# Two recurrence layers on eight cores: whole sequences against two halves of 256 tokens in one event list

## The edit

Each recurrence layer is worked in two halves of 256 tokens, so there are four units: (layer, half). The timeline gives every event of every unit a time by constants (a start and a stretch for each unit), and sorts all events of both layers into one list; a unit's lead or back can stand between another unit's scans. The states at the end of a first half are copied to a carry buffer and start the scans of the second half. Four rows go through one k product (128 x 4 x 256), and each row has a 256-token scan. Weight slots grow from 4 to 6, one of them in the place of a context buffer; the products Wo, fWk, fWr and fWv load their weights once for each half. The head norm's square root, reciprocal and transpose are done once for each unit in place of once for each tile. ScalarE does the norm's scale (Identity with scale and bias) in place of VectorE; GpSimd multiplies v by the bonus, from a copy in SBUF; the sum xa + sx * (...) of the key's mix, which VectorE did, is done on GpSimd as for the others. SiLU and sigmoid are built from Tanh, with one VectorE operation for SiLU. The low ranks are one tile used by row groups, not four zero-padded ones.

```diff
-NREC = CT * RS
-SLOTS = 12
-READ_LAG = 8
-WSLOTS = 4
+UNITS = [(item, r) for item in range(NL) for r in range(2)]
+NRING, RING0 = 3, 5
+HALF = L // 2
+QUADS = RS // 4
+RUNS = 5
+WSLOTS = 6
...
+LEAD_AT = {(0, 0): -5.74, (0, 1): 51.41, (1, 0): 260.8, (1, 1): 383.11}
+LEAD_STRETCH = {(0, 0): 0.52, (0, 1): 1.82, (1, 0): 0.93, (1, 1): 1.69}
+BEAT = {(0, 0): 20.92, (0, 1): 29.35, (1, 0): 15.35, (1, 1): 22.22}
+SCAN_AT = {(0, 0): 82.83, (0, 1): 169.24, (1, 0): 308.98, (1, 1): 453.76}
+BACK_STRETCH = {(0, 0): 1.31, (0, 1): 1.1, (1, 0): 3.0, (1, 1): 6.47}
+TAIL = 13.9
...
 def timeline():
     events = []
-    for item in range(ITEMS):
-        events += lead_units(item) + scan_events(item) + back_units(item)
-    return events
+    for u in UNITS:
+        events += lead_events(u, LEAD_AT[u], LEAD_STRETCH[u])
+        for g in range(CT):
+            events += scan_events(u, g, SCAN_AT[u] + g * BEAT[u])
+        end = SCAN_AT[u] + (CT - 1 + TILE_WHEN["var"]) * BEAT[u] + 0.5
+        events += tail_events(u, end) + back_events(u, end + TAIL, BACK_STRETCH[u])
+    events += at_pace(*LATE_WHEN, [("gemm", FIRST, w, m) for w in (W_LK, W_LV) for m in range(CT)])
+    return [e for _, e in sorted(events, key=lambda x: x[0])]
...
-DVE_MIXES = (KEY,)
+DVE_MIXES = ()
...
# VectorE
-                    dve_.tensor_tensor(
-                        spread, spread,
-                        key[:, g, :].unsqueeze(1).broadcast_to([P, 2, L]), ALU.mult).then_inc(sem["kv_ready"], 1)
...
-                dve_.tensor_tensor_scan(S[:, T % SLOTS, 1:L + 1], decay_[:, g % DECAYS, :], bank[pair % 2 * 2 + T % 2],
-                                        s0[:, g, j:j + 1], ALU.mult, ALU.add).then_inc(sem["state_ready"], 1)
+                k = key[:, g, columns(u[1])].unsqueeze(1).broadcast_to([P, 4, HALF])
+                dve_.tensor_tensor(spread_, spread_, k, ALU.mult).then_inc(sem["kv_ready"], 1)
...
+                    if u[1]:
+                        dve_.wait_ge(sem["carried"], counts("carried", (u[0], 0), g, r))
+                    last = quad_before(u, g, r, RUNS)
+                    if last:
+                        dve_.wait_ge(sem["collect_mm"], counts("collect_mm", *collected(*last)))
...
+                for b in range(2):
+                    slot = run(u, g, r).start + 2 * p + b
+                    reached = dve_.tensor_tensor_scan(S[:, slot, 1:], decay_[:, g, columns(u[1])], fanned(r, p)[:, b * HALF:(b + 1) * HALF],
+                                                      begins(u, g, r)[:, p, b:b + 1], ALU.mult, ALU.add)
+                reached.then_inc(sem["state_ready"], 1)
...
-                    dve_.tensor_tensor(value[:, g, :], bank[5 + counts.tile[tile] % 3], value[:, g, :],
-                                       ALU.mult).then_inc(sem["ring_dve"], 1)
...
-                scaled = dve_.tensor_scalar(xn[:, m, :], xw[:, m, :], mv[:, m, 0:1], nstd[:, 1, m:m + 1], ALU.subtract, ALU.mult)
...
+                elif w == W_G:
+                    dve_.wait_ge(sem["tanh_ready"], counts("tanh_ready", *e))
+                    x = gate[:, m, columns(u[1])]
+                    out = dve_.scalar_tensor_tensor(x, x, 1.0, ps[:, 0:HALF], ALU.add, ALU.mult)
...
# ScalarE
+                scaled = act_.activation(xn[:, m, :], xw[:, row, :], ACT.Identity, scale=nstd[:, 1, row:row + 1], bias=nstd[:, 2, row:row + 1])
...
+                act_.activation(begins((u[0], 1), g, r), S[:, run(u, g, r), HALF].rearrange("p (a b) -> p a b", a=2), ACT.Copy).then_inc(sem["carried"], 1)
...
# GpSimd
-                pool_.tensor_tensor(S[:, T % SLOTS, 0:L], S[:, T % SLOTS, 0:L], recept[:, g, :],
-                                    ALU.mult).then_inc(sem["rS_ready"], 1)
+                states = S[:, first:first + 2, 0:HALF]
+                pool_.tensor_tensor(states, states, recept[:, g, columns(u[1])].unsqueeze(1).broadcast_to([P, 2, HALF]),
+                                    ALU.mult).then_inc(sem["weighed"], 1)
...
+                v = value[:, g, columns(u[1])]
+                pool_.tensor_tensor(v, v, coefs[:, :], ALU.mult).then_inc(sem["bonus_ready"], 1)
...
# layer three
-            vl = own("l3_v", [P, KT - LT, C])
+        vl = w_tile(of_context, ring, VALUES_SLOT)
```

More of the change, by code:

```diff
@@ L521, in gemm_units @@
[L521 to L541, removed]
@@ L544, in beside_units @@
[L544 to L556, removed]
@@ new lines @@
+TILE_WHEN = {W_V: -0.91, "split": -0.4, W_K: -0.36, W_R: -0.46, "bonus": -0.7, "rk": -0.4, "coef": 0.14, W_G: 0.26,
+             "add_y": 1.35, "centre": 1.51, "gate_w": 1.52, "weigh_y": 1.7, "var": 1.59}
+QUAD_WHEN = {"begin": -0.46, "fan": -0.29, "times": 0.02, "scan0": 0.4, "scan1": 0.94, "weigh0": 0.74, "weigh1": 0.75,
+             "carry": 4.13, "collect": 2.54}
+TAIL_WHEN = {"root": 0.23, "newton": 5.58, "turn_r": 7.47, "spread": (7.66, 0.1), "gated": (8.21, 0)}
+BACK_WHEN = {W_O: (1.74, 4.22), "norm": 6.11, ("mix", W_FR): (13.99, 0.97), ("mix", W_FK): (14.71, 2.47), W_FR: (24.0, 3.75),
+             W_FK: (34.2, 2.2), W_FV: (47.92, 2.02)}
@@ new lines, with norm_events, lead_events @@
+LATE_WHEN = (42.22, 4.59)
+def norm_events(where, u, t):
+    units = {"stats": HT, "rsqrt": 2, "scale": HT, "turn": CT}
+    return [x for kind, n in units.items() for x in at_pace(t + NORM_WHEN[kind][0], NORM_WHEN[kind][1], [(where, u, kind, i) for i in range(n)])]
+def lead_events(u, t, stretch):
+    units = {"xx": [("xx", u, c) for c in range(CT)], "lora": [("lora", u, 0), ("lora", u, 1)], "rank": [("rank", u)],
+             "decay": [("decay", u, c) for c in range(CT)], **{f: [("mix", u, f, c) for c in range(CT)] for f in range(NF)}}
+    events = norm_events("front", u, 0) + [x for kind, es in units.items() for x in at_pace(*LEAD_WHEN[kind], es)]
+    return [(t + at * stretch, e) for at, e in events]
@@ new lines, in scan_events @@
+def scan_events(u, g, t):
+    beat = BEAT[u]
+    events = [(t + at * beat, ("gemm", u, kind, g) if kind in (W_V, W_K, W_R, W_G) else (kind, u, g))
+              for kind, at in TILE_WHEN.items() if kind != "bonus" or u[1] == 0]
+    for r in range(QUADS):
+        for kind, at in QUAD_WHEN.items():
+            e = (kind, u, g, r) if kind[-1] not in "01" else (kind[:-1], u, g, r, int(kind[-1]))
+            if kind == "carry" and u[1] or kind == "collect" and r % 2 == 0:
+                continue
+            events.append((t + (r + at) * beat / QUADS, e))
+    return events
@@ new lines, in tail_events, with back_events @@
+def tail_events(u, t):
+    events = [(t + TAIL_WHEN[kind], (kind, u)) for kind in ("root", "newton", "turn_r")]
+    for kind in ("spread", "gated"):
+        events += at_pace(t + TAIL_WHEN[kind][0], TAIL_WHEN[kind][1], [(kind, u, g) for g in range(CT)])
+    return events
+def back_events(u, t, stretch):
+    events = norm_events("back", u, BACK_WHEN["norm"])
+    for w in (W_O, W_FR, W_FK, W_FV):
+        events += at_pace(*BACK_WHEN[w], [("gemm", u, w, m) for m in range(tiles_of(w))])
+    for w in (W_FR, W_FK):
+        events += at_pace(*BACK_WHEN["mix", w], [("ffn_mix", u, w, c) for c in range(CT)])
+    return [(t + at * stretch, e) for at, e in events]
@@ L627 @@
 class Counts:
     def __init__(self, events):
-        self.n, self.at, self.tile, self.tiles, self.weights, self.weight = {}, {}, {}, [], [], {}
+        self.n, self.at, self.tile, self.tiles = {}, {}, {}, []
         for e in events:
             kind = e[2] if e[0] in ("back", "front") else e[0]
[L634 to L648, removed]
+            for signal in SIGNALS.get(kind, ()):
+                self.count(signal, *e[1:] if kind != "turn" else e)
+            if kind == "rsqrt":
@@ L649, in __init__ @@
                 self.count(("norm_variance", "norm_rstd")[e[3]], *e[:2])
-            elif kind == "scale" and e[3] == LAST:
+            elif kind == "scale" and e[3] == HT - 1:
                 self.count("norm_scaled", *e[:2])
@@ L653, in __init__ @@
                 self.count("mix_ready", *e[:-1])
[L654 removed]
+            if kind in ON_RING:
                 self.tile[e] = len(self.tiles)
@@ L657, in __init__ @@
                 self.count("ring_mm", *e)
[L658 to L661, removed]
+                self.count("ring_dve" if taker(e) == DVE_TAKES else "ring_act", *e)
             if kind == "mix":
                 self.count(mixer(e[2]), *e)
[L664 to L679, removed]
+            elif kind == "gemm" and e[2] == W_FK:
+                self.count("squared", *e)
+            elif kind == "gemm" and e[2] == W_FV:
+                self.count("x_ready", *e)
+            elif kind == "gemm" and e[2] in (W_G, W_FR):
+                self.count("tanh_ready", *e)
     def count(self, signal, *step):
@@ new lines, in now, with past, y_bank, quad @@
+        def now(c, r):
+            return xa[:, c, r, 1:]
+        def past(c, r):
+            return xa[:, c, r, 0:HALF]
+        def y_bank(u, g):
+            return bank[4][:, 0:HALF]
+        def quad(u, g, r):
```

(153 more changed lines are left out.)

750 lines of the change are left out of this document (382 added, 368 removed).

## What the kernel has to compute

```python
def recurrence_layer(x, state, ...):
    xa = ln(x)                                   # norm, "front"
    sx = shift(xa, first=state[1]) - xa          # token before, minus this one
    t = tanh((xa + sx * maa_x) @ maa_w1)         # five low ranks of 32
    xw, xk, xv, xr, xg = (xa + sx * (maa_f + t_f @ maa_w2_f) for f in "wkvrg")
    w = exp(-exp(time_decay + tanh(xw @ decay_w1) @ decay_w2))
    r, k, v, g = xr @ Wr.T, xk @ Wk.T, xv @ Wv.T, silu(xg @ Wg.T)
    def step(s, (k_l, v_l, w_l, r_l)):           # s is 16 x 16 for each head
        a = k_l[..., :, None] * v_l[..., None, :]
        return a + w_l[..., None] * s, einsum('bhs,bhst->bht', r_l, faaaa * a + s)
    y = scan(step, s0, (k, v, w, r))             # over 512 tokens
    y = normalise_each_head(y) * gn_w + gn_b
    x = x + (y * g) @ Wo.T
    xc = ln(x); sxc = shift(xc, first=state[0]) - xc      # norm, "back"
    kk = square(relu((xc + sxc * fmaa_k) @ fWk.T))
    return x + sigmoid((xc + sxc * fmaa_r) @ fWr.T) * (kk @ fWv.T)
```

## Where the time went without the edit

| | before |
|---|---|
| median of 3 runs | 1034.49 us (1033.07 to 1041.7) |
| profiled execution, own time | 1032.69 us |
| its span, slowest core | 1031.4 us |
| granted TensorE clock of the cores | 0.870 to 0.876 |
| PE (TensorE) busy | 867.2 us, 84% |
| DVE (VectorE) busy | 611.4 us, 59% |
| ACT (ScalarE) busy | 325.0 us, 32% |
| POOL (GpSimd) busy | 307.3 us, 30% |

### One profiled run, no edit

The page is one execution under the profiler, slowest core; times in us unless marked ns, Lnnn a source line. Parts: engine busy times, 40 slices in busy tenths (PEclk is TensorE's granted clock), DMA queues, the critical chain, the costliest instruction groups (busy, mean ns, idle before and its releaser), DMA issues. The chain is left out here.

```text
span 1031.4 us, 10357 instructions; the slowest of 8 cores (1022.4 to 1031.4 us)
## 1 busy us (share of the span) xinstructions
PE 867.2 (84%) x3648; PEld 417.4 (40%) x3648; DVE 611.4 (59%) x1022; ACT 325.0 (32%) x697; POOL 307.3 (30%) x271
## 2 busy tenths in 40 slices
PE   4888989939888878699998798977769799888798
PEld 2455555413333332344433233332334434434486
DVE  2488888554489889432243789888240254766432
ACT  1498988212112331112021123221012113334242
POOL 0011000143457465212243556556021101232000
PEclk9899999969889796599999879775679898998899
DMA  6463000050000041022210000201012340000120
GB/s 201 92 154 82 2 1 1 1 183 23 0 1 0 1 163 41 1 79 82 82 42 0 0 1 1 88 36 40 1 41 69 92 157 1 2 1 2 62 85 38
DMA packets 12180, 50.14 MB, mean 49 GB/s; under 512 B 2432, under 2 KB 4736, under 8 KB 7424
## 3 DMA queue, kind: packets, MB, share of 16 engines
q1 hardware_dynamic: 11552, 46.31, 14.5%
q10 hardware_dynamic: 576, 3.16, 1.0%
HBM read 46.98 MB, written 2.49 MB: 48 GB/s over the span
## 5 line engine op out<-in xcount | busy, mean ns | idle before, releaser
L1231 POOL TENSOR_TENSOR rw_S<-rw_S,rw_recept 128x512 f32<-128x512 f32 x128 | 149.2, 1178 | 115.7 <-DVE rw_S L958 90.2
L879 PE MATMUL psum<-rw_xm,weights 128*128 128x512 f32 x320 | 168.1, 679 | 10.8 <-POOL rw_xm L1271 6.0
L958 DVE TENSOR_TENSOR_SCAN rw_S<-rw_decay,rw_s,psum 128x512 f32<-128x512 f32 x128 | 158.4, 1269 | 2.3
L879 PEld LDWEIGHTS psum<-rw_xm,weights 128*128 128x128 f32 x320 | 68.5, 220 | 107.2 <-issue 105.0
L453 ACT ACTIVATE l_p<-l_nz,l_nmax 128x512 f32<-128x512 f32 x128 | 91.3, 716 | 28.2 <-DVE l_nmax L398 27.9
L271 PE MATMUL psum<-ident,l_p 128*128 128x128 f32 x512 | 81.6, 284 | 14.7 <-ACT l_pT L445 13.4
L952 DVE TENSOR_TENSOR psum<-psum,rw_key 128x1024 f32<-128x1024 f32 x64 | 77.7, 1214 | 25.3 <-PE psum L802 25.3
L802 PE MATMUL psum<-rw_value_parts,pick 32*128 32x512 f32 x256 | 51.1, 509 | 43.7 <-DVE rw_S L958 43.7
L398 DVE CUSTOM_DVE_ANT_0 l_nz<-psum,l_mask 128x512 f32<-128x512 f32 x128 | 82.8, 683 | 4.4 <-PE psum L280 3.8
L271 PEld LDWEIGHTS psum<-ident,l_p 128*128 128x128 f32 x512 | 61.2, 144 | 53.9 <-ACT l_pT L445 32.6
L1730 DVE CUSTOM_DVE_ANT_0 l_nz<-psum,l_mb 128x512 f32<-128x512 f32 x64 | 41.3, 687 | 48.2 <-PE psum L1549 48.0
(11 more groups left out here) (224 smaller groups left out, 1329.7 us busy)
## 6 DMA issues: line engine op xcount, KB each, us to landing
weights<-in_rw_w SPq DMA_DIRECT2D x16, 1024.0 KB, 5.9
l_m<-in_l_m SPq DMA_DIRECT2D x4, 1024.0 KB, 16.5
l_m<-in_l_m SPq DMA_DIRECT2D x8, 512.0 KB, 3.7
weights<-in_l_wk SPq DMA_DIRECT2D x2, 1024.0 KB, 6.3
weights<-in_l_wv SPq DMA_DIRECT2D x2, 1024.0 KB, 5.3
q_parts<-l_parts SPq DMA_DIRECT2D x4, 384.0 KB, 2.8
l_qs<-q_parts SPq DMA_DIRECT2D x4, 384.0 KB, 4.6
l_cT<-in_cT ACTq DMA_DIRECT2D x1, 1024.0 KB, 5.6
```

What stands on the lines that cost most here:

```text
L879: mm = pe_.matmul(ps, weight[:, k, m * P:(m + 1) * P], x[:, k, :], start=k == 0, stop=k == CT - 1)
L958: dve_.tensor_tensor_scan(S[:, T % SLOTS, 1:L + 1], decay_[:, g % DECAYS, :], bank[pair % 2 * 2 + T % 2], s0[:, g, j:j + 1], ALU.mult, ALU ...
L1231: pool_.tensor_tensor(S[:, T % SLOTS, 0:L], S[:, T % SLOTS, 0:L], recept[:, g, :], ALU.mult).then_inc(sem["rS_ready"], 1)
```

## On the chip

Change in run time: -4.3%.

The changed kernel takes 994.57 us (median of 4 runs, 989.48 to 999.69) against 1038.1 us in the runs beside it. The ratio is 0.957, 95% interval 0.947 to 0.967: faster by 3.3 to 5.3%, some 45 us. Faster was right and 994.6 lies in the range of 925 to 1015, but the gain was 60% of the 75 us forecast. In some runs a lower granted clock on one die made the time 1 to 10% longer; the times and ratios given here leave such runs out.

The account below looks back on a forecast made before the run. No engine bounds all of the 550 us recurrence stage; VectorE and TensorE take turns. VectorE work 365 + idle 70 + stalls 40 = 475 us instead of 550, so 1034.5 - 75, about 960 us, 80% range 925 to 1015.

Parts of the forecast that it names:

- two loads of different engines: Recurrence stage: VectorE's 348 us and TensorE's 378 us at full clock hardly overlap within 550 us; overlapping them is the gain.
- the recurrence stage ends at 756 us and lasts 550: The stage the change acts on was taken as 206 to 756 us, 550 of the kernel's 1031 us.
- VectorE would have 365 us after 348: Recurrence stage: VectorE's work with extra scans and cut operations added and three operations moved off, about 365 us.
- The 128 extra scans: Recurrence stage on VectorE: cutting in two adds 128 scans, estimated to cost 19 us.
- the three moved operations: Off VectorE: norm scale (5.7 us), bonus product (5.4 us) and the sum of the key's mix (5.5 us).
- 70 us of idle VectorE: Estimated VectorE idle time in the parts not covered by overlap, from half the 74 us lead and non-scan stretches.
- the uncovered stretches: First half's lead, last half's end and lead of layer two's second half: 70 us of idle VectorE estimated there.
- 40 us in stalls: Recurrence stage: 40 us estimated for stalls between engines that walk one list.
- the sum could be made on VectorE's time: Recurrence stage: VectorE work 365 + idle 70 + stalls 40 = 475 us instead of 550.
- the moves off VectorE: Norm scale, bonus product and key's mix sum leave VectorE; GpSimd takes on some 20 us above 252.
- The way to the other side: Shared product banks: late evictions stall scans 1 us at 64 quads, 50 us more idle; about 1060 us; slower 0.10.

## Review

### Why the prediction was right in direction and too large

The main cause of the measured gain is the overlap of one half's leads and backs with another half's scans. With every other edit kept but the halves worked one after another, the kernel took 1143.3 us, 11% more than before; with the halves of a layer overlapped but not the layers, 1050.5 us; with all of it, 994.6 us. In the recurrence stage of the traces the cut costs 107 us even with the cheaper parts in place (605.5 to 712.3), overlap returns 153 (to 559.5), and the 46 us between them are the gain.

- That two loads of different engines hardly overlapped, and that laying them over each other was the gain: right. Before, VectorE was busy 130 of 146 us in the scans and 47 of 148 us between the layers. After, three halves scan in a stretch of 282 us with VectorE busy 232 and TensorE 257. The Trainium skill has this as advice ("Perfetto Trace Analysis", section "Optimization Strategy"): where the most contended engine changes over time, interleaving those regimes may help. The runs agree, and they show the price: interleaving inside a layer alone left the kernel 1.8% slower than before (interval 1.1 to 2.4%), because the cut that makes it possible has to be paid first.
- That the recurrence stage ends at 756 us and lasts 550: wrong. The last addition of the second layer ends at about 811 us, so the stage lasted 605 us. The 55 us left out hold the last back, where VectorE idles 44 us. It hid a part of the gain: the last back takes 62 us for half the tokens instead of 92.
- That VectorE would have 365 us after 348, in the stage to 756 us: the increase was forecast as 17 us and was 6 (358 to 364 over the whole stage). The 128 extra scans cost 14 us, not 19, and putting the three moved operations back cost 26 us where 17 were credited. GpSimd was to take on 20 us and took on 35 (266 to 301 us of the 559.5).
- That 70 us of idle VectorE would be left in the uncovered stretches and 40 us in stalls: this is the step that failed. VectorE idles 195 us of the changed stage (559.5 - 364). Of these, 132 lie in the first lead (63), the last half's lead (22) and the last back (47), and 63 inside the scan stretches. Less the 44 us in the part that the stage's wrong end left out, 151 us stand against 110. VectorE's work in the same part is 353 us against 365, which gives some of it back: 504 us, and not 475, for the stage as the forecast had cut it. The first lead alone was put at half of its old length, 37 us, and takes 90. It now holds both of layer three's context products (28 us), which stood between the layers before, and the second half's low ranks, and TensorE sets its length. With three quarters of those context products left out, the first scan started 19 us earlier and the stage was 21 us shorter.
- That the sum could be made on VectorE's time: only in part. It sets the pace in the scans of the first layer's halves. There, with half of the r and gate products left out, 11 us less TensorE work moved the 116th scan by 0.2 us and came back as a lower clock (0.90 against 0.95) and idle time. In the last half's scans, where TensorE is busy 70 of 73 us, the same cut gave 5 us, and 8 us less VectorE work gave 0.7. In the first lead TensorE sets the time. Over the whole stage 33 us less VectorE work (half of each product with k left out) gave 14 to 16 us and 27 us less TensorE work gave 8 to 11, so neither is the bound alone.
- That the moves off VectorE matter: right, and they are the smaller part. With norm scale, bonus product and key sum put back, VectorE had 26 us more and the stage was 14 us longer on the shortest core and 20 us by the median of the eight.
- The granted clock was given no term. It rose from 0.83 to 0.89 over the stage, and the time that TensorE lost to its lower level fell from 76 to 43 us, the largest single item of the gain. Idle time fell by 27 us, and 14 us of extra work went against it.
- The way to the other side, about 1060 us from halves that stall each other over three shared product banks and leave TensorE at the lower clock: it did not come about. The changed kernel shares these banks and gained. Times of that size came from the cut without enough overlap, 1050 us and 1143 us.

What stays open: how the 107 us of the cut split between longer chains and more instructions is known only from the count of TensorE (73 us idle, 19 us clock, 15 us more work), and they hold for the one order inside each half that was run. Whole sequences with the cheaper parts alone were not run. Nor were the tanh forms of SiLU and sigmoid and the single head norm for each unit tried apart.

### What to carry to other kernels

Cutting a stage in two so that its parts can overlap must first repay what the cut costs. A lead or back that is a chain of dependent small steps is hardly shorter for half the data: with the halves worked one after another, a back and a lead took 106 us for half the tokens against about 120 for all of them before. Price the cut by the chain and not by the data, and look for overlap across layers too. And when a stage alternates between two engines, count each stretch by the engine that paces it: 20 us of TensorE work taken out of the first lead gave 21 us, 11 us taken out of the first 116 scans gave nothing, and 6 us taken out of the last half's scans gave 5.

### What the runs showed of the hardware

Taking work off TensorE can lower its clock. With half of the r and gate products left out of the changed kernel, TensorE had 11 us less work in the first 156 us of scans. There the granted clock fell from 0.95 to 0.90, a mean over stretches at the two levels of 1.2 and 2.4 GHz, on all eight cores alike, and the 116th scan ended at the same time to 0.2 us. Where a VectorE product was halved instead, the same scans took 148 us, TensorE was busy 94% of them instead of 91, and the clock was 0.98.

Some VectorE operations on SBUF are not steady while GpSimd works. With the three moved operations put back on VectorE, a sum of 128 x 256 with both inputs in SBUF took 424 ns where no GpSimd operation ran beside it, up to 1307 ns (median of all 16: 574) where GpSimd multiplied or added; from 236 to 240 us, beside a GpSimd sum, it took 0.68 and 0.84 us. The norm scale, 128 x 512 from SBUF, took 534 to 545 ns without a GpSimd product or sum beside it and up to 1457 ns with one. In the changed kernel a sum of 128 x 256 with one input in PSUM took 397 to 425 ns, with GpSimd beside it or not. The Trainium skill, "GPSIMD Engine Reference", section "Specifications", gives GpSimd's SBUF interfaces as shared with VectorE, with contention for VectorE instructions in a 2-port performance mode or with two SBUF inputs; the trace agrees for the two sums. Which of the two cases the norm scale is, no run here shows.
